# Scores of four heads as four 32-row tiles, and three copies per batch moved from ScalarE to VectorE

### What is the reference?

```python
def _L1_attn_ref(x, Wq, Wk, Wv, Wo, bo, Aq, Bq, ...):
    q = _split_heads(_lora_linear(x, Wq, Aq, Bq), b, n)
    k = _split_heads(_lora_linear(x, Wk, Ak, Bk), b, n)
    v = _split_heads(_lora_linear(x, Wv, Av, Bv), b, n)
    attn = jnp.einsum('bhnd,bhmd->bhnm', q, k) * SCALE
    attn = jax.nn.softmax(attn, axis=-1)
    out = jnp.einsum('bhnm,bhmd->bhnd', attn, v)
    out = out.transpose(0, 2, 1, 3).reshape(b, n, c)
    return _lora_linear(out, Wo, Ao, Bo, bias=bo)

x = _layernorm(x + _L0_attn_ref(x, ...), axis=-1)      # causal, one head of 128
x = _layernorm(x + _L0_ffn_ref(x, ...), axis=-1)       # int8 product
x = _layernorm(x + _L1_attn_ref(x, ...), axis=-1)
x = _layernorm(x + _L1_ffn_ref(x, ...), axis=-1)       # 8 experts, top 1, capacity 256
```

### What was edited?

- Heads go into tiles of 32 rows, four side by side on the partitions, where there were two tiles of 64 rows with 34 in use. A step's four score matmuls are issued in a row, after one wait for an exponential.
- The shift's two rows per head leave the stacks. They are a second, accumulating matmul, in a branch of its own: the flag now chooses between two whole versions of a batch's steps (`steps(b, par, True)` and `steps(b, par, False)`). The branch stands ahead of a batch's first scores.
- `probs` has eight buffers instead of four (`DEPTH`).
- The copies `copy_x2T`, `copy_attnT` and `copy_tokT` out of `misc` are VectorE's.
- The loads of the stacks are 16 DMAs of half the size per batch, where there were 8, and two DMAs of zeros per batch are gone. In the first batch one group of heads is loaded ahead of the others, as before.

```diff
-STACK = PAIRS * HD + PARTS
-TWIN = 64
-HEAD_PAIRS = HEADS // 2
-STACK_LOADS = 2 + 2 * 2 * PARTS
+STACK_LOADS = 2 * 2 * HPG
+DEPTH = 8
...
-        probs = sb("probs", [P, 4, 2, SEQ])
+        probs = sb("probs", [P, DEPTH, 2, SEQ])
...
-        stack_q = sb("stack_q", [TWIN + STACK, 2, HEAD_PAIRS, SEQ], F32R)
-        stack_k = sb("stack_k", [TWIN + STACK, 2, HEAD_PAIRS, SEQ], F32R)
+        stack_q = sb("stack_q", [P, 2, GROUPS, SEQ], F32R)
+        stack_k = sb("stack_k", [P, 2, GROUPS, SEQ], F32R)
...
             def load_queries(par, first, n, loaded):
-                for c in range(2):
-                    for s in range(2):
-                        at = TWIN * s + c * PARTS * HD
+                for j in range(HPG):
+                    for c in range(2):
+                        at = QUAD * j + c * PARTS * HD
                         src = parts_dram[0][par, c:c + PARTS].rearrange("i (d h) n -> (i d) h n", d=HD)
                         sp.dma_start(stack_q[at:at + PARTS * HD, par, first:first + n, :].bitcast(F32),
-                                     src[:, s * HEAD_PAIRS + first:s * HEAD_PAIRS + first + n, :]).then_inc(loaded, 16)
+                                     src[:, j * GROUPS + first:j * GROUPS + first + n, :]).then_inc(loaded, 16)
...
-                def scores(b, par, w):
-                    g, mt, half = w // (2 * NT), (w // 2) % NT, w % 2
-                    if is_first(b) and w == 2 * NT:
-                        pe.wait_ge(late_heads_loaded, 16 * (STACK_LOADS - 2))
-                    wait(pe, exp1_done, UNITS * b + max(w - 2, w // 2 - 1))
-                    q = g * (HPG // 2) + half
-                    for i in range(2):
-                        rows = slice(TWIN * i, TWIN * i + STACK)
-                        last = nc.tensor.matmul(unit_of(par, w)[:, i, :], stack_k[rows, par, q, mt * P:(mt + 1) * P],
-                                                stack_q[rows, par, q, :], start=True, stop=True, tile_position=(TWIN * i, 0))
-                    last.then_inc(s1_ready, 1)
+            def scores(b, par, u, shifted):
+                g, mt = u // NT, u % NT
+                if is_first(b) and u == NT:
+                    pe.wait_ge(late_heads_loaded, 16 * STACK_LOADS)
+                wait(pe, exp1_done, UNITS * b + 2 * u - 1)
+                for j in range(HPG):
+                    rows = slice(QUAD * j, QUAD * (j + 1))
+                    dst = unit_of(par, 2 * u + j // 2)[:, j % 2, :]
+                    last = nc.tensor.matmul(dst, stack_k[rows, par, g, mt * P:(mt + 1) * P], stack_q[rows, par, g, :],
+                                            start=True, stop=not shifted, tile_position=(QUAD * j, 0))
+                    if not shifted and j % 2:
+                        last.then_inc(s1_ready, 1)
+                if shifted:
+                    for j in range(HPG):
+                        rows = slice(QUAD * j, QUAD * j + PARTS)
+                        dst = unit_of(par, 2 * u + j // 2)[:, j % 2, :]
+                        last = nc.tensor.matmul(dst, shift_k[rows, :], shift_q[rows, g, :],
+                                                start=False, stop=True, tile_position=(QUAD * j, 0))
+                        if j % 2:
+                            last.then_inc(s1_ready, 1)
...
-                if is_first(b):
-                    largest(0, 0)
-                    scores(0, 0, 0)
-                for v in range(last_step):
-                    scores(b, par, 2 * v + 1)
-                    scores(b, par, 2 * v + 2)
+            def steps(b, par, shifted):
+                scores(b, par, 0, shifted)
+                for v in range(last_step + 1):
+                    if v < last_step:
+                        scores(b, par, v + 1, shifted)
                     if v:
                         outputs(b, par, v - 1)
                     elif not is_first(b):
                         outputs(b - 1, 1 - par, last_step)
                     between(b, par, v)
-                scores(b, par, UNITS - 1)
-                outputs(b, par, last_step - 1)
+
+            def attend(b, par):
+                wait_apart(pe, wide_ready, b + 1)
+                wait_apart(pe, stack_loaded[par], STACK_LOADS * loads(b, par))
+                flag = pe.value_load(wide[0:1, par:par + 1], min_val=0, max_val=1)
+                with pe.If(flag == 1):
+                    largest(b, par)
+                    steps(b, par, True)
+                with pe.Else():
+                    pe.sem_inc(max1_ready, HEADS * NT)
+                    pe.sem_inc(shiftT_ready, 1)
+                    steps(b, par, False)
                 if is_last(b):
                     outputs(b, par, last_step)
-                else:
-                    largest(b + 1, 1 - par)
-                    scores(b + 1, 1 - par, 0)
...
+            def copy_x2T(b):
+                dve.wait_ge(x2T_ready, b + 1)
+                wait(dve, v1_ready, b)
+                nc.vector.tensor_copy(x2T[:], misc[:]).then_inc(x2T_copied, 1)
...
                 if prep:
+                    copy_x2T(b + 1)
                     split(b + 1, 1)
                     split(b + 1, 0)
                     bound_inputs(b + 1)
...
                 if post:
+                    copy_attnT(b - 1)
                     finish_attn(b - 1)
...
                 normalize(b, 0)
                 if post:
+                    copy_tokT(b - 1)
                     default_rows(b - 1)
                     choose(b - 1)
...
                 for w in range(UNITS):
                     act.wait_ge(s1_ready, UNITS * b + w + 1)
-                    wait(act, pv_done, GROUPS * NT * b + w // 2 - 1)
-                    nc.scalar.activation(probs[:, w % 4, :, :], unit_of(par, w)[:], ACT.Exp).then_inc(exp1_done, 1)
-
-                    if w == 2 * 1 + 2 and not is_last(b):
-                        copy_x2T(b + 1)
-                    if w == 2 * 5 + 2 and not is_first(b):
-                        copy_attnT(b - 1)
-                    if w == 2 * 11 + 2 and not is_first(b):
-                        copy_tokT(b - 1)
+                    wait(act, pv_done, GROUPS * NT * b + w // 2 - DEPTH // 2 + 1)
+                    nc.scalar.activation(probs[:, w % DEPTH, :, :], unit_of(par, w)[:], ACT.Exp).then_inc(exp1_done, 1)
```

More of the change, by code:

```diff
@@ L125, in build @@
         empty_row = sb("empty_row", [P, ROW])
-        shift_one = sb("shift_one", [PARTS, SEQ])
-        shift_zero = sb("shift_zero", [PARTS, SEQ])
+        shift_one = sb("shift_one", [PARTS, P])
         w0 = sb("w0", [P, 4, P])
@@ L184, in build @@
         wide = sb("wide", [1, 2], I32)
-        stack_q = sb("stack_q", [TWIN + STACK, 2, HEAD_PAIRS, SEQ], F32R)
-        stack_k = sb("stack_k", [TWIN + STACK, 2, HEAD_PAIRS, SEQ], F32R)
-        stage_q = sb("stage_q", [TWIN + PAIRS * HD, SEQ], F32R)
-        stage_k = sb("stage_k", [TWIN + PAIRS * HD, SEQ], F32R)
+        stack_q = sb("stack_q", [P, 2, GROUPS, SEQ], F32R)
+        stack_k = sb("stack_k", [P, 2, GROUPS, SEQ], F32R)
+        stage_q = sb("stage_q", [P, SEQ], F32R)
+        stage_k = sb("stage_k", [P, SEQ], F32R)
+        shift_q = sb("shift_q", [QUAD * (HPG - 1) + PARTS, GROUPS, SEQ], F32R)
+        shift_k = sb("shift_k", [QUAD * (HPG - 1) + PARTS, P], F32R)
         shift = sb("shift", [P, NT * HEADS])
@@ L309, in build @@
         attn_rstd_done = {n: sem(f"rstd_{n}_done") for n in "tbd"}
-        N_CONST = 14
+        N_CONST = 13
         constants = sem("constants")
@@ L345, in build @@
         shiftT_ready, shiftT_split = sem("shiftT_ready"), sem("shiftT_split")
-        shift_step, pair_staged = sem("shift_step"), sem("pair_staged")
+        shift_step, quad_staged = sem("shift_step"), sem("quad_staged")
         shift_stored, shift_loaded = sem("shift_stored"), sem("shift_loaded")
@@ L411, in _ @@
                          empty_row[:].unsqueeze(1).to_broadcast([P, SLOTS // P, ROW])).then_inc(dispatch_cleared, 16)
-            for par in range(2):
-                for s in range(2):
-                    sp.dma_start(stack_k[TWIN * s + PAIRS * HD:TWIN * s + STACK, par, :, :].bitcast(F32),
-                                 shift_one[:].unsqueeze(1).to_broadcast([PARTS, HEAD_PAIRS, SEQ])) \
-                        .then_inc(stack_ones_set, 16)
+            for j in range(HPG):
+                sp.dma_start(shift_k[QUAD * j:QUAD * j + PARTS, :].bitcast(F32), shift_one[:]).then_inc(stack_ones_set, 16)
             def load_wi(e, par):
@@ L432, in load_keys @@
             def load_keys(par, first, n, loaded):
-                for c in range(2):
-                    for s in range(2):
-                        at = TWIN * s + c * PARTS * HD
-                        src = parts_dram[1][par].rearrange("i (d h) n -> (i d) h n", d=HD)
+                src = parts_dram[1][par].rearrange("i (d h) n -> (i d) h n", d=HD)
+                for j in range(HPG):
+                    for c in range(2):
+                        at = QUAD * j + c * PARTS * HD
```

(112 more changed lines are left out.)

### What does the profiler show before the change?

How to read it: one execution, slowest core, us unless ns; L and a number is a source line. 1 busy time by engine, 2 the same in 40 slices (tenths; PEclk the granted TensorE clock), 3 DMA queues, 4 the chain that set the end, 5 groups by cost and what they waited for, 6 DMA issues and landing times. The chain is left out here.

```text
span 489.7 us, 9075 instructions
## 1 busy us (share of the span) xinstructions
PE 414.8 (85%) x2798; PEld 205.4 (42%) x2798; DVE 252.1 (51%) x909; ACT 318.4 (65%) x433; POOL 141.1 (29%) x193
## 2 busy tenths in 40 slices
PE   5997998154898999999999999999999998408970
PEld 4786786121232244344243343244243333307960
DVE  0475776647334266466466466466465163421460
ACT  2674573003698689889889889889889996013310
POOL 7011111223002022422422522522422333430685
PEclk9999999565999799999999999999999999558995
DMA  7591000019593195295296296296196000015840
GB/s 210 121 304 36 27 0 1 1 58 179 115 168 46 50 183 75 94 181 80 93 172 88 74 171 86 76 171 86 64 171 90 9 1 25 2 36 124 223 127 29
DMA packets 36332, 47.15 MB, mean 96 GB/s; under 512 B 6512, under 2 KB 26876, under 8 KB 35272
## 3 DMA queue, kind: packets, MB, share of 16 engines
q1 hardware_dynamic: 34248, 43.64, 45.5%
q0 software_dynamic: 2048, 3.07, 1.9%
HBM read 28.26 MB, written 20.02 MB: 99 GB/s over the span
## 5 line engine op out<-in xcount | busy, mean ns | idle before, releaser
L1481 ACT ACTIVATE probs<-unit 128x1024 f32<-128x1024 f32 x256 | 250.4, 1030 | 50.9 <-PE unit L846 32.1
L861 PE MATMUL pv<-probs,v 128*32 128x512 f32 x1024 | 138.9, 615 | 1.3 <-ACT probs L1481 0.5
L846 PE MATMUL unit<-stack_q,stack_k 34*128 34x512 f32 x512 | 100.3, 460 | 7.6 <-issue 4.7
L846 PEld LDWEIGHTS unit<-stack_q,stack_k 34*128 34x128 f32 x512 | 41.1, 188 | 63.6 <-ACT probs L1481 39.9
L1612 POOL DMA_INDIRECT dispatch<-rows,slot x32 | 32.3, 1010 | 31.9 <-DVE slot L1280 20.1
L861 PEld LDWEIGHTS pv<-probs,v 128*32 128x32 f32 x1024 | 20.3, 108 | 46.3 <-issue 27.9
L1596 POOL TENSOR_TENSOR rstd_t<-eps_t,half_power 128x4 f32<-128x4 f32 x8 | 8.5, 1057 | 100.0 <-DVE eps_b L1201 100.0
L287 POOL TENSOR_SCALAR norm_f_eps<-norm_f_moments 128x4 f32<-128x4 f32 x8 | 1.8, 230 | 89.8 <-DVE norm_f_moments L281 89.8
L999 DVE TENSOR_REDUCE neg_max<-unit 128x1 f32<-128x128 f32 (+3 forms) x32 | 15.6, 488 | 20.7 <-PE unit L596 20.2
L1114 DVE TENSOR_SCALAR parts_k<-misc 128x512 uint32<-128x512 uint32 x8 | 5.5, 692 | 39.1 <-PE misc L731 39.1
L617 PE MATMUL unit<-probs,p0T 128*128 128x128 f32 x160 | 23.9, 280 | 0.1
(11 more groups left out here) (195 smaller groups left out, 647.6 us busy)
## 6 DMA issues: line engine op xcount, KB each, us to landing
stack_k<-parts_dram_k SPq DMA_DIRECT2D x28, 256.0 KB
stack_q<-parts_dram_q SPq DMA_DIRECT2D x28, 256.0 KB
parts_dram_k<-parts_k SPq DMA_DIRECT2D x8, 512.0 KB, 2.8
parts_dram_q<-parts_q SPq DMA_DIRECT2D x8, 512.0 KB, 2.8
dispatch<-empty_row SPq DMA_DIRECT2D x1, 2080.0 KB, 12.5
oT<-in_L_attn_x SPq DMA_DIRECT2D x8, 256.0 KB, 4.3
wi<-in_L_ffn_wi SPq DMA_DIRECT2D x8, 256.0 KB, 3.4
wo<-in_L_ffn_wo SPq DMA_DIRECT2D x8, 256.0 KB, 3.5
```

The lines of the kernel that those rows point to most:

```text
L846: last = nc.tensor.matmul(unit_of(par, w)[:, i, :], stack_k[rows, par, q, mt * P:(mt + 1) * P], stack_q[rows, par, q, :], start=True, stop ...
L861: last = nc.tensor.matmul(pv[QUAD * j:QUAD * (j + 1), :], v1[:, par, mt, g * HPG + j, :], probs[:, (2 * v + j // 2) % 4, j % 2, :], start= ...
L1481: nc.scalar.activation(probs[:, w % 4, :, :], unit_of(par, w)[:], ACT.Exp).then_inc(exp1_done, 1)
```

### What were the times without the change?

| | |
|---|---|
| time, median of 3 runs | 493.2 us (489.3 to 495.91) |
| profiled execution, its own time | 491.63 us |
| its span | 489.7 us |
| TensorE matmul busy | 414.8 us (85%) |
| TensorE weight load busy | 205.4 us (42%) |
| VectorE busy | 252.1 us (51%) |
| ScalarE busy | 318.4 us (65%) |
| 256 exponentials (L1481) | 250.4 us, from 118.7 to 411.8 us |
| outputs (L861), 1024 matmul records | 138.9 us |
| scores (L846), 512 matmul records | 100.3 us |

### What was expected?

TensorE was taken to bound the second attention layer, ScalarE close behind. Per batch 3.7 us saved and 1.2 given back left about 2.5, 20 us over eight batches; 493 minus 20, rounded up, gave 475 us, range 463 to 490.

### Faster or slower?

Change in run time: +6.3%.

The change makes the kernel slower: 524.31 us (median of 4 runs, 520.82 to 525.82) against 492.8 us (4 runs, 489.3 to 495.91). The ratio is 1.0631, with a 95% interval of 1.0541 to 1.0721. The profiled execution took 520.82 us, with a span of 519.0 us.

The account below looks back on a forecast made before the run.

Parts of the forecast that it names:

- four tiles of 32 rows run together as two did before: Second attention layer's score matmuls: four overlap as a pair does, so a step of four heads loses 0.23 us.
- no longer limits ahead of TensorE: ScalarE in the second attention: without three copies and 1.6 us of output waits, it needs 31.6 us per batch.
- VectorE takes the copies in time: VectorE, busy 22.6 of 37 us, takes three copies of 0.59 us where it waits for TensorE anyway.
- The waits for outputs: ScalarE's 3.2 us of waits in 73 us, 1.6 us per batch, go with twice as many probability buffers.
- some idle time would stay: Steps with a long preparation matmul still leave ScalarE idle, as four scores wait for one exponential with three score buffers.
- I estimate 1.2 us per batch for all this: Time given back per batch: later scores, the flag's branch over a whole batch, and sixteen smaller stack loads.
- the strongest way to the other side: Tiles overlap no more than pairs and the branch stalls TensorE 1 to 2 us: about 504 us; slower had chance 0.10.
- 2.5 had been forecast: Net gain per batch in the second attention, about 2.5 us, making 20 us over eight batches.
- the 3.7 us that the shorter scores were to take off TensorE: Second attention: 0.23 us less in each of 16 steps, TensorE's 36.5 us per batch becoming about 32.8.

### Why was the prediction wrong?

The forecast was 475 us; measured were 524.31 us against 492.8 before, ratio 1.0631 (1.0541 to 1.0721).

The main cause of the slowdown is the branch around a whole batch of TensorE's instructions. The flag used to decide only about a short search. After the change it chooses between two full copies of a batch's steps, and since the flag is never set for these inputs, TensorE jumps over the first copy at the start of each batch. It then idles for 3.2 to 3.8 us until its next instructions are there, and for 7.53 us where the loop also jumps back; seven boundaries make 28.9 us. The first batch adds about 3.6 us, and the lower clock behind the gaps 5.2 us of busy time. Two runs show it from both sides. With the steps written once, the branch put back around the short search and everything else that runs for these inputs kept, the kernel took 482.16 us, 42 us less than with the change; its trace has gaps of at most 0.84 us ahead of the first scores of a batch where the changed kernel has those of 3.2 to 7.5. With nothing but such a branch added to the kernel before, that took 556.34 us, 63 us more; in the traces 40.4 us of the difference are idle time of TensorE and 24.6 us the same matmuls at a lower clock. That it is the length and not the branch was shown by a third: with the copy that is not taken cut to 4 of 16 steps, and the branch left in place, it took 483.84 us, and the gap ahead of the last batch, which lies outside the loop, went from 3.19 to 0.23 us. The queue that loads instructions moved 36 packets in the changed kernel and 18 in the kernel before.

The Trainium skill, page "Runtime: NRT & Kernel Launch", section on instruction fetch mechanics, says that an engine's instructions are prefetched in sequence in blocks of 256, and that a taken branch whose target lies outside what is held forces a fetch from memory and so a stall. The traces agree: three packets, 0.05 MB, of the instruction queue within 10 us around a boundary of the changed kernel, none in the kernel before between 270 and 343 us, in its loop's second pass.

Point by point:

- That four tiles of 32 rows run together as two did before: right. Four scores hold the outputs back by 0.44 us instead of 0.66, as against 0.43 forecast. TensorE's work per batch fell: over 73 us it was busy for 68.05 us with the steps written once, 72.31 in the kernel before.
- That ScalarE "no longer limits ahead of TensorE", and that VectorE takes the copies in time: nothing speaks against it. With the steps written once and the copies given back to ScalarE, the kernel took 485.26 us instead of 482.16, a difference within the spread of the runs; had ScalarE's work bound it, 12 to 14 us would have come back. The waits for outputs went away with the eight probability buffers, at most 0.2 us left of 3.2 in 73 us. But the waits for scores grew from 5.0 to 12.2 us, so ScalarE was idle for longer and not for less; the forecast had said that some idle time would stay, and gave it no size of its own.
- "I estimate 1.2 us per batch for all this", for the later scores, the branch and the sixteen smaller loads: this is the step that failed. The term of the branch alone was 3.2 to 3.8 us of idle time per batch, and 7.53 us at the jump back. I had named it only in the strongest way to the other side, at 1 to 2 us, tied it to tiles that don't overlap, and gave the slower side a chance of 0.10. The chances should have hung on the branch alone.
- What the gap sets off was missing altogether. Behind a gap of 3.58 us the granted clock was 0.51 for 5 us, and outputs of 1.06 us took 1.93.
- The later scores and the loads do cost something, but they don't turn the sign. Without the long branch the forecast of 475 us would still have been 7 us too low, at 482.16 us. Ahead of the first batch TensorE was idle for 5.94 us there instead of 2.94; the sixteen issues that its first scores need took 7.8 us from the first to the end of the last, where eight took 4.4, so the loads are the likely cause, which was not tried. At each later boundary TensorE waited 1.1 to 1.2 us for one exponential, and at five of the seven boundaries the clock fell behind it too (0.95 over 73 us). With the outputs of the last two steps issued between the next batch's first and second scores, it took 477.75 us and the clock stayed at 1.00 from the third batch on, though a wait of 1.19 us was still there, one step later. The steady batch then takes 35.3 us against 36.9 before, 1.6 us less, where 2.5 had been forecast: of the 3.7 us that the shorter scores were to take off TensorE, the larger part turned into its own waits and not into time.

What stays open: whether inside the loop it is the distance of the jump or the loop's body, grown by the second copy, that makes TensorE load anew, and what makes the gap at the jump back twice as long; why the branch added to the kernel before costs 12.03 us in the first batch alone; and how the 11 us that remain with the steps written once divide over the tiles, the buffers and the copies, as no run changed the tiles or the buffers alone.

### What carries over to other kernels?

Count the instructions that a taken branch jumps over, also when the arm that they belong to never runs: a rare case belongs in a short arm off the main path, with the common code written once. Look for the price at the first instruction behind the branch, as idle time "issue" that nothing explains, and beside it at the packets of the instruction queue; then compare TensorE's busy time for the same matmuls, which shows what the clock took. And when the work of an engine that goes through a fixed order is shortened, ask which single wait it will meet next: here 1.6 us of 3.7 per batch came through even in the best order that was tried.

### What did the runs show of the hardware?

- TensorE behind a branch over a batch's instructions stood still for 2.36 to 4.09 us, and for 7.53 to 8.68 us where the loop's jump back came with it. Behind the same branch over a quarter of these instructions it was 0.16 to 2.00 us. The jump back of the loop in the kernel before showed no gap of its own in TensorE's work; the group of six scores around it took 1.42 us instead of 0.96.
- In the kernel before, the second pass of a loop over two batches ran with no packet of the instruction queue from 270 to 343 us, in which 524 matmuls and 524 weight loads were recorded. What the first pass had brought did not have to come again.
- A gap of 3.58 us was followed by about 5 us at a granted clock of 0.51. Two of 0.38 and 1.19 us, with four matmuls between them, were followed by a clock of 0.50 from 234 to 236 us, but the same pair did not cost clock at every boundary. With the outputs of two steps between gaps of 0.62 and 1.19 us, the clock stayed at 1.00 from the third batch on.
- Four f32r matmuls of 32 rows and 512 columns in four row tiles take 0.44 us until the next group starts, and two of 34 rows in two tiles 0.43 us: in this kernel the two further tiles come nearly free.
